# Both attentions: score maxima go from their SBUF tile straight to the query tile, one transfer a row

## The chip, the cores and the metric

The kernel runs on one core of a Trainium2 chip, as one launch. The metric is the device time in microseconds. A run has the five engines that the profile names: PE (TensorE) with its weight loads (PEld), DVE (VectorE), ACT (ScalarE), POOL (GpSimd) and SP (SyncE), which here only waits and issues DMA transfers.

## The reference

Two layers on x of 8 batches x 256 tokens x 256 features. Each has a cross attention to ctx_1024 and a mixture of experts, both with a residual:

```python
x = x + L0_xattn(layernorm(x), ctx, ctx, mask, ...)   # 16 heads of 16, masked softmax
x = x + L0_ffn(layernorm(x), ...)                     # 4 experts, top 1
x = x + L1_xattn(layernorm(x), ctx, ctx, ...)         # softmax in blocks of 64 x 64
x = x + L1_ffn(layernorm(x), ...)                     # 8 experts, top 2
```

In the first attention a softmax runs over all 256 keys. In the second, queries and keys are cut into blocks of 64; a softmax runs over the 64 keys of one block, and the results of the blocks are added up for each query. So the first has one maximum for each head and query, the second four.

## The kernel before, in words

attention() is called for both layers; `sparse` is true in the second. All five engines run their own instruction lists and meet only through semaphores. The loop steps() goes over the 8 batches, two to a turn of the hardware loop, with the first two and the last two written out.

A batch's queries and keys are projected, split into three bfloat16 parts each (parts), stored to DRAM and read back by SP's stack() in another layout: tile qs (a_qs in the profile) has 96 rows (6 slots of 16) of query parts by 16 heads by 256 queries, ks (a_ks) likewise. One matmul over these 96 rows gives a head's scores.

Scores are computed twice. scores_q (L901) gives them with queries on partitions, and VectorE takes the maximum of each (maximum, L714 or L722). TensorE turns the maxima (max_turn, L909); max_parts (L729, L731) writes them, negated, to tile mp (a_mp) as a bfloat16 high part and a rest: mp is 128 x 2 x 256, its partition is block x 16 + head, its middle index the part. NC is the number of blocks, 1 in the first attention and 4 in the second. scores_k (L921) computes the scores again with keys on partitions; its matmul runs over 96 + 2 x NC rows (one more in the first attention for unseen keys), of which the 2 x NC extra rows of qs are the maxima and those of ks marks of ones. So the score arrives in PSUM with its maximum subtracted, ScalarE takes the exponential (L629), and outputs (L948) multiplies by the values.

The maxima must move from 16 x NC partitions of mp to 2 x NC partitions of qs, each row being all heads by all queries (8 KB). That is SP's max_rows (L410): NC stores of 16 KB to the DRAM tensor maxima (L416), a wait for them, one read into rows 96 and up of qs (L418). TensorE waits for it at the first scores_k of a batch (L915).

What sets the order around this: SP's list for a turn is load (the context tile of batch i+2, L386), the second half of stack() for batch i+1 (12 transfers of 64 KB, L407), store_parts (L396) and the first half of stack() for batch i+2, then max_rows for batch i+1. It goes strictly in this order. TensorE's list for batch i begins with scores_q of the first heads of batch i+1, then scores_k of head 0 of batch i (which needs the rows), turn_x and turn_c for batch i+2 (transposes of the tokens and of the context tile, L849), and so on through the 16 heads; max_turn for batch i+1 comes at head 10 or 11. VectorE's max_parts follows one head later. Batches alternate between two tiles of qs and ks.

Of the kernel before, what the change touches and what calls it, by code (L numbers as in the profile page):

```python
# [18 lines left out]
BF16 = mybir.dt.bfloat16  # L19
# [8 lines left out]
B, S, D = 8, 256, 256  # L28
H, DK = 16, 16
# [4 lines left out]
NBLK = S // BLOCK  # L34
# [3 lines left out]
SROWS = SLOTS * DK  # L38
# [241 lines left out]
def attention(nc, c, ins, layer):  # L280
    sparse = layer == 1
    NC = NBLK if sparse else 1
    MR = 2 * NC
    FALL = SROWS + MR
# [5 lines left out]
    with ExitStack() as st:  # L290
        def sb(name, shape, dt):
# [8 lines left out]
        qs = [sb(f"qs{p}", [P, H, S], BF16) for p in range(2)]  # L300
# [6 lines left out]
        mp, marks = sb("mp", [P, 2, S], BF16), sb("marks", [P, S], BF16)  # L307
        oT = [sb(f"oT{p}", [P, OUTS, S], F32) for p in range(2)]
        names = ("cst eps root rstd stat var xn xT_ps xT cT_ps cT q_ps qf k_ps kf v_ps v q_hi q_rest q_mid q_parts k_hi k_rest "
                 "k_mid k_parts stack_lo stack_hi s_ps max mT_ps m_step m_parts m_rows st_ps exp p o_ps o_step o y_ps y mark kmark "  # L310
                 "q_sent k_sent m_sent")
        if sparse:
            times = sb("times", [P, 512], F32)
            names += " times o_out rec mzero"
# [5 lines left out]
        else:  # L320
            rec = sb("rec", [P, S], F32)
            counts = [sb(f"counts{p}", [P, KT * S], I32) for p in range(2)]
# [3 lines left out]
        s = sems(nc, f"a{layer}", names)  # L326
# [34 lines left out]
        def later(b, first=1):  # L361

            return not isinstance(b, int) or b >= first
# [13 lines left out]
        @block.sync  # L377
        def _(sp):
            def counts(*values):

                return [v if isinstance(v, int) else sp.to_reg(v) for v in values]

            def load(b, p):
                if later(b, 2):
                    sp.wait_ge(s["cT_ps"], b - 1)
                sp.dma_start(ctx_sb[p][:, :, :], ctx[bass.ds(b, 1), :, :].rearrange("o (t p) d -> p (o t) d", p=P)  # L386
                             ).then_inc(s["ctx"][p], 16)

            def store_parts(b):
                left, ready = counts(STACKED * b, b + 1)  # L390
                if later(b):
                    sp.wait_ge(s["stack_lo"], left)
                    sp.wait_ge(s["stack_hi"], left)
                for n, (split, stored) in enumerate((("q_parts", "q_sent"), ("k_parts", "k_sent"))):
                    sp.wait_ge(s[split], ready)
                    sp.dma_start(c.parts_dram[n].rearrange("a (t p) q -> p a t q", p=P), parts[n][:, :, :, :]).then_inc(s[stored], 16)  # L396

            def stack(b, p, half):

                read, sent = counts(H * (b - 2) + (half + 1) * H // 2, 16 * (b + 1))  # L400
                heads, done = slice(half * H // 2, (half + 1) * H // 2), s["stack_hi" if half else "stack_lo"]
                if later(b, 2):
                    sp.wait_ge(s["st_ps"], read)
                for n, (dst, order, stored) in enumerate(((qs[p], Q_PART, "q_sent"), (ks[p], K_PART, "k_sent"))):
                    sp.wait_ge(s[stored], sent)
                    for slot, part in enumerate(order):
                        sp.dma_start(dst[slot * DK:(slot + 1) * DK, heads, :],  # L407
                                     c.parts_dram[n, part].rearrange("(h d) q -> d h q", d=DK)[:, heads, :]).then_inc(done, 16)

            def max_rows(b, p):  # L410
                ready, left, sent = counts(b + 1, 16 * b, 16 * NC * (b + 1))
                sp.wait_ge(s["m_parts"], ready)
                if later(b):
                    sp.wait_ge(s["m_rows"], left)
                for n in range(NC):
                    sp.dma_start(c.max_dram[n].rearrange("a h q -> h a q"), mp[n * H:(n + 1) * H, :, :]).then_inc(s["m_sent"], 16)  # L416
                sp.wait_ge(s["m_sent"], sent)
                sp.dma_start(qs[p][SROWS:FALL, :, :], c.max_dram[0:NC].rearrange("n a h q -> (n a) h q")).then_inc(s["m_rows"], 16)  # L418

            for b in range(2):  # L420
                load(b, b)
            sp.wait_ge(s["mark"], 3 if sparse else 2)
            for p in range(2):
                sp.dma_start(ks[p][SROWS:FALL, :, :], marks[SROWS:FALL, :].unsqueeze(1).broadcast_to([MR, H, S])
                             ).then_inc(s["kmark"], 16)
                if not sparse:
                    sp.dma_start(qs[p][FALL:KROWS, :, :], fall.unsqueeze(1).broadcast_to([1, H, S])
                                 ).then_inc(s["kmark"], 16)
            store_parts(0)
            stack(0, 0, 0)  # L430
            stack(0, 0, 1)
            store_parts(1)
            stack(1, 1, 0)
            max_rows(0, 0)
            for i, p, has_max, has_prep in steps(sp):
                if has_prep:
                    load(i + 2, p)
                if has_max:
                    stack(i + 1, 1 - p, 1)
                if has_prep:  # L440
                    store_parts(i + 2)
                    stack(i + 2, p, 0)
                if has_max:
                    max_rows(i + 1, 1 - p)
# [214 lines left out]
        def _(dve):  # L659
# [64 lines left out]
            def max_parts(b):  # L724
                dve.wait_ge(s["mT_ps"], b + 1)
                if later(b):
                    dve.wait_ge(s["m_sent"], 16 * NC * b)
                n = NC * H
                nc.vector.tensor_scalar(mp[0:n, 0, :], M1[0:n, 0:S], -1.0, None, ALU.mult).then_inc(s["m_step"], 1)  # L729
                dve.wait_ge(s["m_step"], b + 1)  # L730
                nc.vector.scalar_tensor_tensor(mp[0:n, 1, :], M1[0:n, 0:S], -1.0, mp[0:n, 0, :], ALU.mult, ALU.subtract  # L731
                                               ).then_inc(s["m_parts"], 1)
# [49 lines left out]
            if sparse:  # L782
                dve.wait_ge(s["mzero"], 1)

                for t in range(KT):
                    for r in range(NBLK):
                        q = slice(t * S + r * BLOCK, t * S + (r + 1) * BLOCK)
# [57 lines left out]
        def _(pe):  # L845
# [66 lines left out]
            def scores_k(b, p, n):  # L912

                if n == 0:
                    pe.wait_ge(s["m_rows"], 16 * (b + 1))  # L915
                    if not sparse:
                        pe.wait_ge(s["fall"][p], 8 * (b - p) + 16)
                if later(b) or n >= 2:
                    pe.wait_ge(s["p" if sparse else "exp"], H * b + n - 1)
                for t in range(KT):  # L920
                    op = nc.tensor.matmul(ps_st[:, n % 2, t * S:(t + 1) * S], ks[p][0:KROWS, head(n), t * P:(t + 1) * P],  # L921
                                          qs[p][0:KROWS, head(n), :], start=True, stop=True)
                op.then_inc(s["st_ps"], 1)
# [635 lines left out]
def program(nc, ins, out):  # L1559
    c = Core()  # L1560
    c.out = out
    c.parts_dram = nc.dram_tensor("parts", [2, 3, D, S], BF16, kind="Internal").ap()
    c.unseen_dram = nc.dram_tensor("unseen_keys", [B, S], BF16, kind="Internal").ap()
    c.max_dram = nc.dram_tensor("maxima", [NBLK, 2, H, S], BF16, kind="Internal").ap()
    with ExitStack() as st:
        def sb(name, shape, dt=F32):
            return st.enter_context(nc.sbuf_tensor(name, shape, dt))
# [40 lines left out]
```

## Time and profile before

| What | Value |
|---|---|
| Time, median of 3 runs | 1087.38 us (1086.91 to 1087.67) |
| Span of the profiled execution (first to last instruction) | 1086.2 us |
| PE busy | 805.1 us, 74% |
| PEld busy | 607.3 us, 56% |
| DVE busy | 658.5 us, 61% |
| ACT busy | 454.5 us, 42% |
| POOL busy | 439.4 us, 40% |
| Granted TensorE clock, mean | 0.859 of full speed |

The time of the profiled execution on its own isn't given apart from its span; the runs' median is 1.2 us above that span. The first attention runs from about 37 to 320 us, the second from about 543 to 820 us; the mixtures lie between and behind. A row of a timeline gives the start and the duration in us, the engine, the line of kernel.py, the operation with its tiles, and in brackets how long the engine stood still before it and who released it. The granted clock is 1.00 at 2.4 GHz and 0.50 at 1.2 GHz.

### The profile page before, as it was taken

The numbers are of one execution on the slowest core, as the hardware profiler recorded it, in microseconds if no ns is written. First come the engines' busy times: TensorE is split into PE (matmuls) and PEld (weight loads), VectorE is DVE, ScalarE is ACT, GpSimd is POOL, SyncE is SP. The second block draws the span as 40 slices with busy tenths as digits, with TensorE's granted clock in tenths as the row PEclk, the third lists the DMA queues.
The fourth block names the chain that finished last, engine by engine and source line by source line (L and its number), as shares of the span: only waits on it lengthen the run. The fifth ranks groups of instructions, "written<-read, shape, count | busy, mean of one in ns | idle before, by whom it ended". The sixth has DMA issues, their size and how long they took to land. (4 is left out here: it accounts for less than half of the span.)

```text
span 1086.2 us, 19597 instructions
## 1 busy us (share of the span) xinstructions
PE 805.1 (74%) x6105; PEld 607.3 (56%) x6107; DVE 658.5 (61%) x1702; ACT 454.5 (42%) x744; POOL 439.4 (40%) x416
## 2 busy tenths in 40 slices
PE   2667877878785589999266789889885449999900
PEld 1424544555443589999243556656554449999800
DVE  4477788888957612222425798979976752323358
ACT  4414434444341254444041666656562125555421
POOL 1005566656892022221040354545453035555434
PEclk9868899999996589999775998989996569999955
DMA  6054445344411111110236544544312102222251
GB/s 184 22 146 130 100 87 138 99 117 105 119 41 40 58 40 34 39 38 26 87 85 129 138 127 118 140 117 135 100 45 69 58 29 69 72 68 72 59 182 60
DMA packets 126242, 95.73 MB, mean 88 GB/s; under 512 B 14325, under 2 KB 119061, under 8 KB 125974
## 3 DMA queue, kind: packets, MB, share of 16 engines
q1 hardware_dynamic: 104454, 60.30, 21.9%
q10 hardware_dynamic: 16160, 19.47, 5.5%
q0 software_dynamic: 5568, 15.21, 4.6%
q8 instruction: 31, 0.51, 0.2%
q14 instruction: 29, 0.24, 0.1%
HBM read 67.62 MB, written 27.14 MB: 87 GB/s over the span
## 5 line engine op out<-in xcount | busy, mean ns | idle before, releaser
L629 ACT ACTIVATE a_pt<-ps 128x512 f32<-128x512 f32 x256 | 144.9, 598 | 216.3 <-PE ps L921 200.2
L463 POOL TENSOR_TENSOR a_pt<-a_pt,a_counts 128x512 int32<-128x512 int32 x128 | 166.8, 1326 | 124.7 <-ACT a_pt L629 124.2
L1509 PE MATMUL ps<-f_xsT,f_w 128*128 128x128 f32 x1232 | 150.4, 279 | 0.0
L901 PE MATMUL ps<-a_ks,a_qs 96*128 96x256 bf16 x512 | 99.9, 306 | 63.3 <-DVE a_m L714 42.5
L1509 PEld LDWEIGHTS ps<-f_xsT,f_w 128*128 128x128 f32 x1232 | 145.8, 196 | 0.1
L1538 PE MATMUL ps<-w,f_hT 128*128 x616 | 142.8, 380 | 1.6 <-DVE f_y L1387 1.6
L1380 DVE TENSOR_TENSOR f_hT<-ps,f_b 128x512 f32<-128x512 f32 (+1 forms) x58 | 50.2, 866 | 136.5 <-PE ps L1509 136.5
L1178 POOL DMA_INDIRECT results<-f_y,f_target x58 | 57.4, 989 | 161.3 <-DVE f_y L1387 161.3
L1538 PEld LDWEIGHTS ps<-w,f_hT 128*128 128x128 f32 x616 | 112.6, 190 | 15.3 <-issue 2.4
L921 PE MATMUL ps<-a_qs,a_ks 99*128 99x256 bf16 (+1 forms) x512 | 97.3, 285 | 27.9 <-DMA a_qs<-maxima 17.0
L751 DVE RECIPROCAL a_sums<-a_sums 128x128 f32<-128x128 f32 x128 | 112.8, 918 | 6.6 <-ACT a_out L583 6.6
L722 DVE TENSOR_REDUCE a_m<-ps 128x8 f32<-128x512 f32 x128 | 81.3, 677 | 55.9 <-PE ps L901 54.7
L714 DVE CUSTOM_DVE_ANT_0 ps<-ps,a_floor 128x256 f32<-128x256 f32 x256 | 100.3, 452 | 16.7 <-issue 16.6
L901 PEld LDWEIGHTS ps<-a_ks,a_qs 96*128 96x128 bf16 x512 | 42.5, 104 | 117.7 <-DVE a_m L714 64.1
L1165 POOL DMA_INDIRECT f_xs<-normed,f_source x58 | 60.0, 1035 | 107.0 <-DVE f_source L1373 81.0
L1224 ACT COPY f_w<-w 128x1024 f32 (+1 forms) x58 | 76.6, 1325 | 28.4 <-issue 18.4
L921 PEld LDWEIGHTS ps<-a_qs,a_ks 99*128 99x128 bf16 (+1 forms) x512 | 46.0, 101 | 64.7 <-ACT a_pt L629 21.9
L1234 ACT ACTIVATE f_hT<-f_hT 128x512 f32<-128x512 f32 (+1 forms) x58 | 44.6, 770 | 86.1 <-DVE f_hT L1380 86.1
L1387 DVE TENSOR_TENSOR f_y<-ps,f_b 128x256 f32<-128x256 f32 x58 | 24.6, 425 | 88.1 <-PE ps L1538 88.1
L948 PE MATMUL ps<-a_pt,a_vz 128*32 128x256 f32 x1024 | 70.2, 393 | 4.7 <-POOL a_pt L463 3.4
L948 PE MATMUL ps<-a_pt,den_ones 128*32 128x256 f32 x1024 | 70.3, 393 | 0.0
L471 POOL TENSOR_TENSOR a_sums<-a_sums,a_times 128x256 f32<-128x256 f32 x32 | 23.3, 728 | 106.1 <-DVE a_sums L751 105.9
(221 smaller groups left out, 1246.4 us busy)
## 6 DMA issues: line engine op xcount, KB each, us to landing
w<-in_L_ffn_W ACTq DMA_DIRECT2D x32, 512.0 KB, 3.9
parts<-a_parts SPq DMA_DIRECT2D x32, 384.0 KB, 3.0
a_qs<-parts SPq DMA_DIRECT2D x192, 64.0 KB, 2.9
a_ks<-parts SPq DMA_DIRECT2D x192, 64.0 KB, 2.8
w<-results SPq DMA_DIRECT2D x12, 512.0 KB, 6.3
a_ctx<-in_ctx SPq DMA_DIRECT2D x16, 256.0 KB, 3.2
normed<-f_xn SPq DMA_DIRECT2D x8, 512.0 KB, 2.9
x<-in_x ACTq DMA_DIRECT2D x1, 2048.0 KB, 17.6
```

The source lines that it names most:

```text
L463: nc.gpsimd.tensor_tensor(bits, bits, counts[p][:, :], ALU.mult).then_inc(s["p"], 1)
L629: nc.scalar.activation(pt[:, n % PB, :], ps_st[:, n % 2, :], ACT.Exp).then_inc(s["p" if sparse else "exp"], 1)
L714: op = nc.vector.tensor_tensor_reduce(out=scores, in0=scores, scale=1.0, scalar=-2 * NEG, op0=ALU.add, op1=ALU.max, in1=floor[:, t, :], ac ...
L722: nc.vector.tensor_reduce(dst, src, AX.X, ALU.max).then_inc(s["max"], 1)
L751: nc.vector.reciprocal(quarter, quarter).then_inc(s["rec"], 1)
L901: op = nc.tensor.matmul(ps_s[:, n % 2, t * S:(t + 1) * S], qs[p][0:SROWS, head(n), t * P:(t + 1) * P], ks[p][0:SROWS, head(n), :], start=T ...
L921: op = nc.tensor.matmul(ps_st[:, n % 2, t * S:(t + 1) * S], ks[p][0:KROWS, head(n), t * P:(t + 1) * P], qs[p][0:KROWS, head(n), :], start= ...
L948: op = nc.tensor.matmul(out, lhs, rhs, start=start, stop=stop, tile_position=(0, 32 * g), skip_group_check=not sparse)
L1165: nc.gpsimd.indirect_dma_start(out=xs[p][:, :], out_offset=None, in_=xn_dram[:, :], in_offset=bass.IndirectOffsetOnAxis(ap=source[:, j:j + ...
L1224: nc.scalar.copy(w1[p][:, :], c.w1[:, bass.ds(e * (KT * F), KT * F)]).then_inc(s["w1"], 1)
L1509: op = nc.tensor.matmul(ps_h[p][:, f * P:(f + 1) * P], w1[p][:, k * F + f * P:k * F + (f + 1) * P], xsT[p][:, k, :], start=k == 0, stop=k ...
L1538: op = nc.tensor.matmul(ps_y, hT[p][:, f, :], c.w2[:, bass.ds(e * (FT * D) + f * D, D)], start=f == 0, stop=f == FT - 1)
```

## The change

max_rows no longer goes through DRAM. For each part a and each block n it issues one transfer of 16 partitions of mp (512 bytes each) to one row of qs: two transfers in the first attention, eight in the second. The transfers of the high part wait for its own instruction (m_step), those of the rest for m_parts. SP no longer waits for a transfer to land here. In place of the wait for the row transfer of the batch before, SP waits until scores_k has read the tile's rows two batches earlier (st_ps). max_parts waits for the rows of the batch before instead of its stores, TensorE for 32 x NC instead of 16 counts a batch. The DRAM tensor and the semaphore m_sent are gone.

```diff
             def max_rows(b, p):
-                ready, left, sent = counts(b + 1, 16 * b, 16 * NC * (b + 1))
-                sp.wait_ge(s["m_parts"], ready)
-                if later(b):
-                    sp.wait_ge(s["m_rows"], left)
-                for n in range(NC):
-                    sp.dma_start(c.max_dram[n].rearrange("a h q -> h a q"), mp[n * H:(n + 1) * H, :, :]).then_inc(s["m_sent"], 16)
-                sp.wait_ge(s["m_sent"], sent)
-                sp.dma_start(qs[p][SROWS:FALL, :, :], c.max_dram[0:NC].rearrange("n a h q -> (n a) h q")).then_inc(s["m_rows"], 16)
+                step, ready, read = counts(b + 1, b + 1, H * (b - 1))
+                if later(b, 2):
+                    sp.wait_ge(s["st_ps"], read)
+                for a, (split, at) in enumerate((("m_step", step), ("m_parts", ready))):
+                    sp.wait_ge(s[split], at)
+                    for n in range(NC):
+                        row = SROWS + 2 * n + a
+                        sp.dma_start(qs[p][row:row + 1, :, :], mp[n * H:(n + 1) * H, a, :]).then_inc(s["m_rows"], 16)
...
             def max_parts(b):
                 dve.wait_ge(s["mT_ps"], b + 1)
                 if later(b):
-                    dve.wait_ge(s["m_sent"], 16 * NC * b)
+                    dve.wait_ge(s["m_rows"], 32 * NC * b)
...
                 if n == 0:
-                    pe.wait_ge(s["m_rows"], 16 * (b + 1))
+                    pe.wait_ge(s["m_rows"], 32 * NC * (b + 1))
```

## Rows read from the trace of the kernel before

**Rows 1.** Waits between engines: us in total, times, longest us.
```profile
PE ps L921 <- DMA a_qs<-maxima: 17.0, 9, 3.9
```

**Rows 2.** Waits of SP's queue, same columns.
```profile
SPq L418 <- DMA maxima<-a_mp: 30.6, 16, 3.0
```

**Rows 3.** Timeline of PE, first attention, one batch's end.
```profile
151.81 0.39 PE L901 MATMUL ps<-a_ks,a_qs 96*128 96x256 bf16 x2 [3.27 <-DVE a_m L714]
```

**Rows 4.** Timeline of PE, second attention: first scores_k and turn_c of batches.
```profile
590.97 0.61 PE L921 MATMUL ps<-a_qs,a_ks 104*128 104x256 bf16 x2 [2.87 <-DMA a_qs<-maxima]
...
592.22 1.06 PE L849 MATMUL ps<-ident,a_ctx 128*128 128x128 f32 x4
...
620.05 0.61 PE L921 MATMUL ps<-a_qs,a_ks 104*128 104x256 bf16 x2 [3.92 <-DMA a_qs<-maxima]
...
649.84 0.39 PE L921 MATMUL ps<-a_qs,a_ks 104*128 104x256 bf16 x2 [2.13 <-DMA a_qs<-maxima]
...
651.12 1.11 PE L849 MATMUL ps<-ident,a_ctx 128*128 128x128 f32 x4 [0.36 <-DMA a_ctx<-in_ctx]
...
682.03 0.39 PE L921 MATMUL ps<-a_qs,a_ks 104*128 104x256 bf16 x2 [2.34 <-DMA a_qs<-maxima]
...
711.32 0.39 PE L921 MATMUL ps<-a_qs,a_ks 104*128 104x256 bf16 x2 [2.50 <-DMA a_qs<-maxima]
...
712.98 1.11 PE L849 MATMUL ps<-ident,a_ctx 128*128 128x128 f32 x4 [0.72 <-DMA a_ctx<-in_ctx]
...
742.03 0.39 PE L921 MATMUL ps<-a_qs,a_ks 104*128 104x256 bf16 x2 [0.69 <-DMA a_qs<-maxima]
...
743.65 0.66 PE L849 MATMUL ps<-ident,a_ctx 128*128 128x128 f32 x4 [0.69 <-DMA a_ctx<-in_ctx]
```

**Rows 5.** Timeline of SP's queue: hand-overs of both attentions (duration is that of the issue).
```profile
148.16 0.24 SPq L418 DMA_DIRECT2D a_qs<-maxima  x1
...
585.04 1.83 SPq L416 DMA_DIRECT2D maxima<-a_mp  x4
...
613.03 2.91 SPq L416 DMA_DIRECT2D maxima<-a_mp  x4
...
642.90 1.71 SPq L416 DMA_DIRECT2D maxima<-a_mp  x4
...
674.87 1.70 SPq L416 DMA_DIRECT2D maxima<-a_mp  x4
...
701.04 2.79 SPq L407 DMA_DIRECT2D a_ks<-parts  x6
704.01 1.70 SPq L416 DMA_DIRECT2D maxima<-a_mp  x4
708.73 0.28 SPq L418 DMA_DIRECT2D a_qs<-maxima  x1
709.73 0.41 SPq L386 DMA_DIRECT2D a_ctx<-in_ctx  x1
...
736.53 1.70 SPq L416 DMA_DIRECT2D maxima<-a_mp  x4
```

**Rows 6.** Timeline of DVE, second attention, batch 4.
```profile
703.56 0.42 DVE L731 SCALAR_TENSOR_TENSOR a_mp<-ps,a_mp 64x256 bf16<-64x256 f32 x1
```

**Rows 7.** Stretches: length, busy us of PE, PEld, DVE, ACT, POOL, PEclk, DMA share, GB/s.
```profile
652.00:657.00 5.00, 5.00 (x18) 3.70 (x16) 2.15 (x3) 1.18 (x2) 0.00 (x0) 0.50 0.30 84
713.00:718.00 5.00, 5.00 (x17) 4.09 (x18) 2.15 (x3) 1.18 (x2) 0.00 (x0) 0.50 0.46 110
```

**Rows 8.** Tile maxima: issue ns min/median/max, first and last start; us to landing.
```profile
L416 SPq DMA_DIRECT2D maxima<-a_mp x40: 302/423/1397, 80.4 to 791.0; - x40
...
DMA to landing us min/median/max: 1.4/1.9/3.4
```

**Rows 9.** Tile a_mp: issue ns min/median/max of transfers from it.
```profile
L427 SPq DMA_DIRECT2D a_qs<-a_mp x2: 542/578/613, 39.6 to 41.0; - x2
```

**Rows 10.** Tile a_ctx: us from issue to landing.
```profile
DMA to landing us min/median/max: 2.7/3.2/3.9
```

More of the change, by code:

```diff
@@ L310, in attention @@
                  "k_mid k_parts stack_lo stack_hi s_ps max mT_ps m_step m_parts m_rows st_ps exp p o_ps o_step o y_ps y mark kmark "
-                 "q_sent k_sent m_sent")
+                 "q_sent k_sent")
         if sparse:
@@ L1563, in program @@
     c.unseen_dram = nc.dram_tensor("unseen_keys", [B, S], BF16, kind="Internal").ap()
-    c.max_dram = nc.dram_tensor("maxima", [NBLK, 2, H, S], BF16, kind="Internal").ap()
     with ExitStack() as st:
```

## The prediction, made before the result was known

> **What bounds the kernel now.** I read the sum of waits first, because the change touches one hand-over between engines and not an engine's load. TensorE stands still for the tile that the change feeds, a_qs from the DRAM tensor maxima, for 17.0 us in 9 waits [rows 1]; SP's queue stands still for the store ahead of it for 30.6 us in 16 waits, one per batch and layer [rows 2]. Next I asked where these waits lie, in the order of time. In the first attention TensorE stops at the end of each batch for VectorE's running maxima (3.27 us at 151.81) and not for the rows [rows 3]; of the 17.0 us only about 0.4 lie there, at its last batch. All the rest lies in the second attention, whose eight batches I call 0 to 7: each time, TensorE has nothing to do until the rows land, from 0.69 us (at 742.03) to 3.92 us (at 620.05) [rows 4].
>
> The path that the change cuts is seen best in SP's queue for batch 4 [rows 5]. VectorE's second max_parts instruction (L731, 0.42 us) ends at 703.98 [rows 6]; SP has issued twelve transfers of stack() until 703.83 and starts the four stores of max_rows at 704.01, T0 in what follows. They are issued in 1.70 us, SP waits until 708.73 for them to land, issues the read back, and then, at 709.73, the next context tile. TensorE goes on at 711.32 [rows 4], that is T0 + 7.3. The same distance is 5.9 for batch 0, 7.0, 6.9 and 7.2 for batches 1 to 3, and 5.5 for batch 5 (both views, subtracting); I take batches 6 and 7, which aren't shown, as 5.5.
>
> This distance is on the path that sets the end. From the restart in batch 3 (682.03) to the next T0 (704.01) pass 22.0 us, in which TensorE waits for little; then 7.3 us of hand-over follow, and this loop of 29.3 us is the whole period. A microsecond less in the hand-over should shorten the period as far as nothing else comes in its place.
>
> Two other things hang on the same queue. The context tile that turn_c needs is issued behind max_rows: TensorE waits for it at 651.12, 712.98 and 743.65 [rows 4]. And the granted clock falls to 0.50 (1.2 GHz) behind the idle time of batches 2 and 4: it is 0.50 over 652 to 657 and over 713 to 718 [rows 7]. Behind the shorter stops of batch 5 it stays up: turn_c's four transposes take 0.66 us there, where they take 1.11 in batches 2 and 4 [rows 4]. This shows in the distance from a restart to the next T0: 25.0 us from 649.84 and 25.2 from 711.32, against 22.0 from 682.03, though batch 3 had 2.34 us of idle time and kept its clock [rows 4, 5].
>
> **The change part by part.** *Removed:* the stores to DRAM, SP's wait for them, the read back, and SP's wait for the read back of the batch before. *Added:* in the first attention two transfers of 8 KB per batch, in the second eight, each from 16 partitions of a_mp to one partition of a_qs.
>
> Their issue: a store from the same tile took 423 ns (median of 40) [rows 8], so eight take 3.4 us. Bounds: its minimum of 302 gives 2.4, and L427, which also writes a single row of a_qs from a_mp, though by a broadcast, took 578 (542 to 613) [rows 9], 4.6 us. I take 423, since source, queue and the unbroadcast form are the same.
>
> Their landing: a store landed 1.9 us after its issue began, 1.4 to 3.4 [rows 8]; the read back of batch 4 took from 708.73 to 711.32, 2.6 us. The new transfer has the source of the one and the destination of the other, so both bound it; I take 1.9, as it moves the store's pieces of 512 B. The last of eight starts at T0 + 7 x 0.423 = T0 + 3.0, so the rows are there at T0 + 4.9 (4.0 to 6.4 over minimum issue with median landing and median issue with the longest landing).
>
> SP's new wait on st_ps asks for what stack() in front of it has already waited for, so it costs nothing; the context load and the other half of stack() are queued behind it. The first four transfers could start at m_step, before L731, but SP isn't free until 703.83: at most 0.2 us, not counted. VectorE's wait in max_parts moves from the stores of the batch before to its rows, which landed some 20 us earlier: nothing. The wait of TensorE is the same with another count.
>
> What is late next: the context tile. SP issues it at T0 + 3.4 + 0.3 (between the read back's end and this issue lay 0.72 in batch 4, less in others), and it lands 3.2 us after (median; 2.7 to 3.9) [rows 10], at T0 + 6.9. TensorE itself would be at turn_c 1.25 us after its restart (590.97 to 592.22), at T0 + 6.15. So turn_c starts at T0 + 6.9. It started at T0 + 7.2, 8.3, 8.2, 8.1, 9.0 and 7.1 in batches 0 to 5. (651.12, 712.98 and 743.65 less their T0; batches 1 and 3 by their restart and 1.25 or, at full clock, 0.9.) The gain is 0.3 + 1.4 + 1.3 + 1.2 + 2.1 + 0.2 = 6.5 us. Batches 6 and 7 load no context: 5.5 - 4.9 = 0.6 each. Together 7.7, and 0.4 for the last batch of the first attention. Its other batches are covered by VectorE's maxima: the read back issued at 148.16 [rows 5] has landed, with batch 4's 2.6 us, a microsecond before the wait that ends at 151.81. If that cover were gone, the shorter path there would be gain, not loss.
>
> The clock: behind batches 2 and 4 the idle time falls from 2.1 + 0.4 and 2.5 + 0.7 us to about 1.2 (the wait for turn_c's tile), below batch 5's 0.69 + 0.69, where the clock stayed at 2.4 GHz. So I expect both to keep it, and the 25.0 and 25.2 us to become 22.0: 3.0 + 3.2, less the 0.4 and 0.7 of context waits already counted, 5.1 us.
>
> The sum is 7.7 + 0.4 + 5.1 = 13.2 us. The profiled span is 1086.2 us and the runs' median 1087.4, so 1.2 lie around the span and stay: 1087.4 - 13.2 = 1074.2.
>
> **The rivals.** (a) *The clock stays low.* Batch 3 kept its clock with 2.34 us of idle time and batch 2 lost it with hardly more, so idle time alone doesn't decide. With one or both falls left: 1076.7 to 1079.3. Chance 0.20.
>
> (b) *The rows land late*, 3.4 us after issue as the slowest store: T0 + 6.4, turn_c at T0 + 7.6. Gains -0.4, 0.7, 0.6, 0.5, 1.4, -0.5, and -0.9 in each of the last two: 0.5, with the clock 3 to 6: 1081 to 1085. For it: four of eight hand-overs are slow now; against: what is slow in them is SP's wait for a store to DRAM, which goes. Chance 0.14.
>
> (c) *Nothing is won.* With 0.58 us per issue (L427) the context lands at T0 + 8.1, the gains are -0.9, 0.2, 0.1, 0, 0.9 and -1.0, the last rows at T0 + 6.0 lose 0.5 twice: 1.7 us lost, and about as much back from a clock that is kept once. 1086 to 1089. That the rows were off the path altogether would give the same, but TensorE's stops [rows 4] speak against it. Chance 0.11.
>
> (d) *Slower: eight issues instead of five hold up SP.* It turns at 8x + 3.5 = 8.0, x = 0.56 us per issue. At L427's longest, 0.613, the context lands at T0 + 8.4: -1.2, -0.1, -0.2, -0.3, 0.6, -1.3, the last two -0.7 each: -3.9. Batches 1 to 5 then stop as long as now and keep their clock falls: 1091. Against it: stack()'s transfers, no broadcasts either, take 2.79/6 = 0.465 each [rows 5]. Chance 0.10.
> The Trainium skill (DMA: Bandwidth & Descriptors, Rules for kernel authors) says to coalesce many small transfers, as under 64 KB one mostly pays overhead; that speaks for (d), since one of 64 KB and four of 16 KB become eight of 8 KB. Were its fixed 2.0 us (same page, Anatomy of one DMA) paid one after another, eight would be 16 us a batch, by estimate. The trace agrees only as to issue: stack()'s six are 0.465 us apart, so they overlap.
>
> **How the numbers follow.** My forecast, 1074.2, has 0.45; (a) 0.20, (b) 0.14, (c) 0.11, (d) 0.10. Faster by over 0.2% (2.2 us; about what a measurement can tell) are the forecast, (a) and (b): 0.79; the same 0.11; slower 0.10. The range: below, every term at its better end but the issue (rows landing at 1.4, context at 2.7, 0.9 back in batch 1's clock) adds some 4.5 us: 1069.5. Above, it takes in (b) and the lower edge of (c): 1086.5; beyond lie (d) and the rest of (c), under 0.2.
>
> **What would show it.** Per batch of the second attention eight issues of a_qs<-a_mp in about 3.4 us; TensorE's wait for them nearly gone in batches 2 to 4, and a wait for a_ctx of about 0.8 in its place; turn_c at T0 + 6.9; a clock of 1.00 where it was 0.50 behind batches 2 and 4; periods of about 28 us; the first attention as before. I am wrong if the issues take over 0.5 us, if the rows land over 2.6 us after issue, if VectorE's maxima end last at the restart, or if the clock falls at another place.

## The result: 1 % slower, and the profile after

The changed kernel takes 1098.08 us (median of 4 runs, 1095.77 to 1099.04), the kernel before 1087.14 beside it: a ratio of 1.0099, interval 1.0077 to 1.012. I had forecast 1074.2. The profiled execution has a span of 1096.9 us.

The order of reading is that of before. First the sum of waits, which answers to [rows 1]:

```profile
PE ps L921 <- DMA a_qs<-a_mp: 18.7, 8, 3.5
```

One wait is gone (9 before, 8 now; it is that of the first attention's last batch), and the eight of the second attention have grown in sum, from some 16.6 to 18.7 us. SP's wait for its own store [rows 2] is gone, as meant. Next the tile a_mp, which answers to [rows 8]: issues in ns (min/median/max, first and last start), and microseconds to landing.

```profile
L418 SPq DMA_DIRECT2D a_qs<-a_mp x80: 508/589/1607, 78.1 to 803.1; - x80
...
DMA to landing us min/median/max: 1.8/1.9/3.7
```

The landing is the 1.9 us that I took. The issue is not: 589 ns and not 423, above both my bounds (302 and 578), and one took 1607. SP's queue in the second attention shows what that makes, against [rows 5]:

```profile
582.95 5.00 SPq L418 DMA_DIRECT2D a_qs<-a_mp  x8
...
645.54 5.96 SPq L418 DMA_DIRECT2D a_qs<-a_mp  x8
651.88 0.41 SPq L386 DMA_DIRECT2D a_ctx<-in_ctx  x1
...
710.57 5.83 SPq L418 DMA_DIRECT2D a_qs<-a_mp  x8
717.11 0.41 SPq L386 DMA_DIRECT2D a_ctx<-in_ctx  x1
742.60 4.95 SPq L418 DMA_DIRECT2D a_qs<-a_mp  x8
```

Eight issues take 5.0 us where nothing disturbs them (batches 0, 5, 6: 4.93 to 5.00), 0.62 us from one to the next, and 5.56 to 5.96 in batches 1 to 4 and 7. The context tile leaves SP behind them, on average 5.8 us after T0, where it was 4.4. TensorE's rows against [rows 4]:

```profile
652.91 0.39 PE L921 MATMUL ps<-a_qs,a_ks 104*128 104x256 bf16 x2 [2.45 <-DMA a_qs<-a_mp]
...
655.10 0.93 PE L849 MATMUL ps<-ident,a_ctx 128*128 128x128 f32 x4 [1.33 <-DMA a_ctx<-in_ctx]
...
717.82 0.39 PE L921 MATMUL ps<-a_qs,a_ks 104*128 104x256 bf16 x2 [2.51 <-DMA a_qs<-a_mp]
...
720.53 1.11 PE L849 MATMUL ps<-ident,a_ctx 128*128 128x128 f32 x4 [1.85 <-DMA a_ctx<-in_ctx]
```

TensorE now stops twice in each of batches 0 to 5: for the rows (1.33 to 3.52 us) and, 1.9 to 2.7 us on, for the context tile (0.67 to 1.85). turn_c starts at T0 + 8.46, 8.90, 9.56, 9.45, 9.96 and 8.15 in batches 0 to 5; before it was 7.18, 8.27, 8.22, 8.06, 8.97 and 7.12. The clock is low behind turn_c in batch 1 for longer than before (0.50 over 622 to 627, where it had 0.88), and now also behind batches 3 and 5 (0.67 over 751 to 756), where it had stayed up. Stretches of the kernel after, columns as in [rows 7]:

```profile
622.00:627.00 5.00, 5.00 (x17) 4.09 (x18) 2.15 (x3) 1.18 (x2) 0.00 (x0) 0.50 0.45 115
...
689.00:694.00 5.00, 5.00 (x30) 3.49 (x32) 2.48 (x5) 1.31 (x3) 0.00 (x0) 0.61 0.27 45
```

Counted from the start of the second attention to TensorE's restart in batch 7, the kernel before takes 252.14 us and the changed one 264.09: 11.95 more, which is the whole difference of the profiled spans and some. The hand-overs (T0 to turn_c, or to the restart in batches 6 and 7) hold 8.8 of it, 6.66 in batches 0 to 5 and 0.59 and 1.54 in the last two. The rest, 3.2, lies between a hand-over and the next T0, with both signs (+2.67 behind batch 3, -1.48 behind batches 2 and 4), mostly by where the clock is low.

### The profile page after: what moved, and what is told of

Read it like the earlier page. It is cut to its first block and busy times, and to the rows that moved or that the text cites. A ratio compares the mean times of both kernels' runs of the same rounds, so it can differ in the third digit from the quotient of the medians.

```text
span 1096.9 us, 19622 instructions
## 1 busy us (share of the span) xinstructions
PE 807.1 (74%) x6106; PEld 609.2 (56%) x6107; DVE 659.2 (60%) x1702; ACT 454.0 (41%) x744; POOL 438.8 (40%) x416
## 5 line engine op out<-in xcount | busy, mean ns | idle before, releaser
L921 PE MATMUL ps<-a_qs,a_ks 99*128 99x256 bf16 (+1 forms) x512 | 96.6, 283 | 30.4 <-DMA a_qs<-a_mp 18.7
L921 PEld LDWEIGHTS ps<-a_qs,a_ks 99*128 99x128 bf16 (+1 forms) x512 | 45.8, 101 | 65.5 <-ACT a_pt L629 22.2
```

## The experiments

### Where the loss lies

**One attention each.** Two kernels make the change in one attention only and keep the way through DRAM in the other (below, that with the change in the first; the other has `if sparse`). The expectation of the first calls two theories M (the issue price and the queue behind it) and R2 (nothing in the first attention).

```diff
-            def max_rows(b, p):
+            if not sparse:
+                def max_rows(b, p):
...
+            else:
+                def max_rows(b, p):
+                    ready, left, sent = counts(b + 1, 16 * b, 16 * NC * (b + 1))
...
+                    sp.dma_start(qs[p][SROWS:FALL, :, :], c.max_dram[0:NC].rearrange("n a h q -> (n a) h q")).then_inc(s["m_rows"], 16)
```

> The change in the first attention alone (2 transfers a batch there); the second keeps the way through DRAM. Theory M (the loss is SP's queue in the second attention: eight issues about 0.62 us apart, the context tile behind them): the first attention gains what the second's start shows, some 2 us, so 1084 to 1086, and turn_c of the second attention stands as in the kernel before. Rival R1 (a direct row transfer is as dear on SP's queue in the first attention too, and costs wherever it stands): 1087 or more. Rival R2 (the gain at the first attention is chance between executions): the same as before within 1 us.

Measured: 1087.94 us, ratio 1.0002 (0.998 to 1.0023). The first attention neither gains nor loses, as R2 says; M had 1084 to 1086. The start of the second attention differs between kernels whose first attention is the same (543.18 before, 540.43 with the change in the second alone), so a gain read off one pair of traces there means nothing.

> The change in the second attention alone (8 transfers a batch there). Theory M: the whole loss and no gain from the first attention: 1099 to 1101, issues of 0.59 us as in the changed kernel, context waits of 0.7 to 1.9 us at turn_c. Rival R1: part of the loss lies in the first attention, so 1093 to 1097.

Measured: 1096.99 us, ratio 1.0104 (1.0059 to 1.0149). Against the kernel before, run beside it, this is the whole loss (1.0099), and it lies in the second attention, where a batch has eight transfers and not two. The time itself is just under R1's upper end and below M's range, and the interval is wide enough for some tenths of a per cent either way.

**The context tile ahead of the rows.** In the changed kernel SP issues the context tile's load before max_rows and not behind it.

```diff
-            max_rows(0, 0)
...
+                max_rows(i, p)
...
-                if has_max:
-                    max_rows(i + 1, 1 - p)
```

> The changed kernel with the load of the context tile issued ahead of max_rows in SP's list instead of behind it, in both attentions. Theory M with the context tile as what ends last: the waits of turn_c (7.6 us over six batches) go, the rows come 0.45 us later in each of six batches (2.7 us), so some 5 us less than the changed kernel, and some of the clock falls with it: 1088 to 1093. Rival R5 (the rows end last; the wait for the context tile is only their shadow): 1098 to 1101.

Measured: 1091.74 us, ratio 1.0035 (1.0016 to 1.0053). TensorE, batch 2:

```profile
652.87 0.39 PE L919 MATMUL ps<-a_qs,a_ks 104*128 104x256 bf16 x2 [2.88 <-DMA a_qs<-a_mp]
...
653.56 0.60 PE L847 MATMUL ps<-ident,a_ctx 128*128 128x128 f32 x4
```

The second stop is gone and turn_c follows the rows at once. The waits for the rows sum to 22.2 us now, for they are issued later by one load. 0.0064 of the ratio, some 7 us, was the context tile queued behind eight issues; the other 4 us go with the rows, the only wait left at the start of a batch (22.2 us where the kernel before has 17.0).

**Eight stores.** The kernel before, with each of its four stores cut in two, so that the DRAM path has eight issues of the size of the new ones.

```diff
-                    sp.dma_start(c.max_dram[n].rearrange("a h q -> h a q"), mp[n * H:(n + 1) * H, :, :]).then_inc(s["m_sent"], 16)
+                    for a in range(2):
+                        sp.dma_start(c.max_dram[n, a], mp[n * H:(n + 1) * H, a, :]).then_inc(s["m_sent"], 16)
```

> The kernel before, with each store to DRAM cut in two, one per part: 8 stores of 8 KB and one read back a batch in the second attention, 2 and one in the first. No single-row transfer. Theory M (number of issues on SP's queue ahead of the rows and the context tile): 4 more issues of 0.42 us in each of eight batches, 13.6 us in all, less where the wait for the stores hides them, and more where the clock falls: 1094 to 1106. Rival R7 (single-row transfers are what is slow, the count of issues hides under the wait for the stores): 1085 to 1091.

Measured: 1103.02 us, ratio 1.0134 (1.0116 to 1.0152). SP's queue, batches 4 and 5:

```profile
711.70 4.34 SPq L417 DMA_DIRECT2D maxima<-a_mp  x8
717.21 0.27 SPq L419 DMA_DIRECT2D a_qs<-maxima  x1
...
745.12 3.56 SPq L417 DMA_DIRECT2D maxima<-a_mp  x8
```

A store is still 420 ns (median), and doubling their count alone costs at least as much as the whole change did (the intervals overlap a little). What counts is the issues ahead of the rows and of the context tile.

### How many transfers

Four kernels put the rows in another order: first the high parts of all blocks, then the rests, with the marks of the keys set to match. Partitions of a_mp that lie together then go to rows that lie together, and one transfer can carry two or four blocks.

```diff
-                    for n in range(NC):
-                        row = SROWS + 2 * n + a
-                        sp.dma_start(qs[p][row:row + 1, :, :], mp[n * H:(n + 1) * H, a, :]).then_inc(s["m_rows"], 16)
+                    row = SROWS + NC * a
+                    sp.dma_start(qs[p][row:row + NC, :, :], mp[0:NC * H, a, :]).then_inc(s["m_rows"], 16)
...
-                for n, (base, sign) in enumerate(((0, -2), (1, 2))):
+                for n, base in enumerate((0, -NBLK)):
...
+                    nc.gpsimd.affine_select(out=rows, in_=rows, compare_op=ALU.not_equal, fill=1.0, base=base,
+                                            pattern=[[-1, NBLK], [0, BLOCK]], channel_multiplier=1).then_inc(s["mark"], 1)
```

**Two transfers** (the diff above):

> The changed kernel with the extra rows of the second attention ordered by part and then block (marks ordered likewise), so that each part goes in one transfer of 64 partitions to 4 rows: 2 instead of 8 transfers a batch, the same bytes and pieces. Theory M (price by issue): 2 x 0.62 = 1.2 us of issue, rows at T0 + 2.6, context tile at T0 + 4.8; both earlier than TensorE and VectorE get there, so the idle time before scores_k of 0.7 to 3.9 us goes, and the clock falls with it: 1067 to 1075. Rival R3 (the price is set by the pieces of 512 bytes, 16 for 0.62 us, not by the transfer): 2 x 2.4 us of issue, no better than eight transfers: 1095 to 1099. Rival R4 (the landing of a row transfer grows with its size and bounds): rows at T0 + 4 to 5, 1078 to 1086.

**Two, with the context tile ahead of them** (both edits):

> The two-transfer kernel with the context tile issued ahead of the rows. Theory M with VectorE's normalised tokens as what ends last at the start of a batch once the queue is short: no gain, 1070 to 1074. Rival R8 (the context tile is still what ends last): 1064 to 1069.

**Four**, of two blocks each, in the second attention:

```diff
+                PER = 2 if sparse else 1
...
+                    for n in range(0, NC, PER):
+                        row = SROWS + NC * a + n
+                        sp.dma_start(qs[p][row:row + PER, :, :], mp[n * H:(n + PER) * H, a, :]).then_inc(s["m_rows"], 16)
```

> The two-transfer kernel with each part of the second attention cut in two: 4 transfers a batch of 32 partitions to 2 rows. Theory M (price by issue, 0.6 us each): rows issued by T0 + 2.4, context tile at T0 + 6.1 to 6.4, about where VectorE lets TensorE come anyway, so 1072 to 1078, on a line between two (1071.7) and eight transfers (1098) that is flat at its lower end. Rival R3 (price by pieces, which are the same in all three): as with two or as with eight, not between. Rival R6 (two rows at a time land later, as fewer engines carry them): over 1080.

**Six**: two for the high parts, four for the rests (PER is (2, 1)).

> The two-transfer kernel with the high parts in 2 transfers of two rows and the rests in 4 of one row: 6 transfers a batch, about 3.7 us of issue, which is near the 3.4 us that the forecast took for eight. Theory M (only the price of an issue was mis-sized in the forecast; the rest of its sum holds): rows at T0 + 5.0, context tile issued at T0 + 3.9, turn_c at T0 + 7.2, the clock kept in most batches: 1073 to 1080. Rival R9 (the step from four transfers, 1070.5, to eight, 1098, isn't the price but a queue that fills behind some number of transfers, or single-row transfers as such): 1085 or more.

Measured, with the changed kernel as the first line (issue: median of one, and of all in batch 5):

| transfers per batch | time, us | ratio to before (interval) | one issue | all, batch 5 |
|---|---|---|---|---|
| 8 | 1098.08 | 1.0099 (1.0077 to 1.012) | 589 ns | 4.95 us |
| 6 | 1087.31 | 0.9995 (0.9972 to 1.0018) | 589 ns | 3.87 us |
| 4 | 1070.53 | 0.9832 (0.9816 to 0.9849) | 611 ns | 2.62 us |
| 2 | 1071.72 | 0.986 (0.9824 to 0.9895) | 560 ns | 1.18 us |
| 2, context ahead | 1071.51 | 0.985 (0.9833 to 0.9867) | | |

A wider transfer costs SP hardly more than a narrow one. Four came out below the range expected (1072 to 1078), and not between two and eight but level with two; two, with and without the context tile ahead, came out as expected. With four the queue is short enough; SP, then TensorE, batch 4:

```profile
696.79 2.60 SPq L419 DMA_DIRECT2D a_qs<-a_mp  x4
700.00 0.41 SPq L386 DMA_DIRECT2D a_ctx<-in_ctx  x1
```

```profile
701.58 0.39 PE L922 MATMUL ps<-a_qs,a_ks 104*128 104x256 bf16 x2
702.69 0.66 PE L850 MATMUL ps<-ident,a_xn 128*128 128x128 f32 x4 [0.73 <-DVE a_xn L665]
703.28 0.65 PE L850 MATMUL ps<-ident,a_ctx 128*128 128x128 f32 x4
```

TensorE stands still neither for rows nor for the context tile, only 0.73 us for VectorE's normalised input, and the clock is full over the whole period, which becomes 27.4 us:

```profile
700.00:727.00 27.00, 25.32 (x239) 17.20 (x234) 25.74 (x39) 17.97 (x34) 15.38 (x16) 1.00 0.51 138
```

So the path without DRAM does gain, 15 to 18 us, if it is issued in four or two pieces; and moving the context tile ahead of two adds nothing, as it is no longer waited for. These versions beat both kernels. The Trainium skill (DMA: Bandwidth & Descriptors, Rules for kernel authors) says to coalesce small transfers; the order of the table agrees down to four, and two are no better than four.

Six missed: five issues before and six shorter hand-overs after should have given 1073 to 1080. SP's and TensorE's rows of batches 1 and 5 say why not:

```profile
612.24 4.88 SPq L419 DMA_DIRECT2D a_qs<-a_mp  x6
...
736.22 3.87 SPq L419 DMA_DIRECT2D a_qs<-a_mp  x6
```

```profile
618.45 0.39 PE L922 MATMUL ps<-a_qs,a_ks 104*128 104x256 bf16 x2 [2.96 <-DMA a_qs<-a_mp]
...
620.66 1.11 PE L850 MATMUL ps<-ident,a_ctx 128*128 128x128 f32 x4 [1.38 <-DMA a_ctx<-in_ctx]
```

In batches 0, 5, 6 and 7 six take 3.82 to 3.90 us, as counted; in batches 1 to 4 they take 4.38 to 5.21, and turn_c is at T0 + 7.7 to 9.2. One issue in each of these batches is 0.5 to 1.1 us longer. That is the same group of batches that was slow in the kernel before.

### What sets the price of an issue

Two kernels with two wide transfers add transfers behind max_rows in the first attention, where the rows are covered; they write places that nothing reads.

```diff
+                if not sparse:
+                    sp.dma_start(mp[64:64 + H, 0, :], mp[0:H, 0, :]).then_inc(s["m_rows"], 16)
+                    sp.dma_start(c.price_dram, mp[0:H, 0, :]).then_inc(s["m_rows"], 16)
+                    sp.dma_start(qs[p][KROWS:KROWS + 1, 0:B, :], c.unseen_dram).then_inc(s["m_rows"], 16)
+                    sp.dma_start(mp[64:64 + B, 1, :], c.unseen_dram).then_inc(s["m_rows"], 16)
```

> The two-transfer kernel, with four more transfers behind the rows of each batch of the first attention, whose data nobody uses, to read the price of an issue: (1) 16 rows of a_mp to 16 other rows of a_mp, (2) the same 16 rows to a DRAM tensor, (3) 8 rows of the DRAM tensor unseen_keys, 512 bytes each, to a single row of a_qs, (4) the same 8 rows to 8 rows of a_mp. Theory S (both ends in SBUF is what makes an issue 0.5 to 0.6 us instead of 0.42): (1) 0.55 to 0.6, (2), (3) and (4) 0.4 to 0.45. Rival O (pieces that go to a single partition make it): (3) 0.55 to 0.6, the others 0.4 to 0.45. Rival Q (an issue is dear when the queue still works on the one before): all about 0.42 to 0.6, growing down the row.

```profile
214.15 1.15 SPq L417 DMA_DIRECT2D a_qs<-a_mp  x2
215.34 0.59 SPq L419 DMA_DIRECT2D a_mp<-a_mp  x1
215.97 0.66 SPq L420 DMA_DIRECT2D price<-a_mp  x1
216.68 0.28 SPq L421 DMA_DIRECT2D a_qs<-unseen_keys  x1
217.00 0.28 SPq L422 DMA_DIRECT2D a_mp<-unseen_keys  x1
```

That the destination lies on one partition is not the price: SBUF to SBUF over 16 partitions costs 0.59 as well, and a read from DRAM 0.28 into one partition or eight. But a store that cost 0.42 cost 0.64 (median) here. The second kernel changes the order: a read behind the rows, two stores, an SBUF-to-SBUF transfer, a read.

> The two-transfer kernel with five more transfers behind the rows of each batch of the first attention, data unused: (1) a read of 8 rows from DRAM to a_mp, right behind the direct rows, (2) and (3) two stores of 16 rows of a_mp to DRAM, (4) 16 rows of a_mp to other rows of a_mp, (5) a read from DRAM as in (1). Theory Q (an issue pays for the transfer in front of it: dear behind one that has both ends in SBUF): (1) and (5) 0.5 to 0.6 us, (2), (3) and (4) 0.28 to 0.45. Rival S (an issue pays for its own ends): (1) and (5) 0.28, (2) and (3) 0.42, (4) 0.59.

```profile
247.50 1.15 SPq L417 DMA_DIRECT2D a_qs<-a_mp  x2
248.69 0.48 SPq L419 DMA_DIRECT2D a_mp<-unseen_keys  x1
249.22 0.47 SPq L420 DMA_DIRECT2D price<-a_mp  x1
249.73 0.42 SPq L421 DMA_DIRECT2D price<-a_mp  x1
250.19 0.54 SPq L422 DMA_DIRECT2D a_mp<-a_mp  x1
250.77 0.48 SPq L423 DMA_DIRECT2D a_mp<-unseen_keys  x1
```

Neither S nor Q came out whole: both terms are there. The figures that follow are medians over the eight batches. A transfer has a price by its ends: read 0.28, store 0.42, SBUF to SBUF 0.54 (each behind a read or a store). And what follows an SBUF-to-SBUF transfer pays more: a read 0.48, a store 0.64, another of its kind 0.59.

### The long issue of batches 1 to 4

In the traces of the kernel before, the changed one and that with six, a packet of 16 KB on a queue of kind "instruction" moves within about 3 us behind T0 in each of batches 1 to 4, and in none of batches 0, 5 and 6; in batch 7 one moves 3.7 to 3.9 us behind T0 in the first two, where of these only the changed kernel is still issuing (5.79 us). DMA queues of the kernel after over 2 us of batch 1 (packets, MB, share of 16 engines):

```profile
q1 hardware_dynamic: 106, 0.03, 7.3%
q8 instruction: 1, 0.02, 3.3%
```

3.3% of 16 engines over 2 us are 1.06 us on one engine. Falling together is no cause, so seven kernels shift TensorE's code by small matmuls without a use ahead of its first instruction of the second attention.

```diff
+            if sparse:
+                for n in range(64):
+                    nc.tensor.matmul(M1[:, 0:32], c.ident[:, :], c.ident[:, 0:32], start=True, stop=True)
```

**64 in the kernel before:**

> The kernel before, with 64 small matmuls (32 columns, into a PSUM bank that the next instruction overwrites) ahead of TensorE's first instruction of the second attention, where TensorE waits 23 us for VectorE anyway. They do no work; they move all TensorE code behind them by 64 matmuls and 64 weight loads. Theory F: the long issues of b1 to b4 are instruction fetches of TensorE, one 16 KB packet every 256 of its instructions, and a batch here has some 244 matmuls and 243 loads, so the fetch falls on the same place of each of these batches, 2 us behind the first transfer of the rows. Moved by half a packet it falls elsewhere: the time from the first issue of the rows to turn_c becomes 7.1 to 7.3 us in b1 to b4 too (it was 8.27, 8.22, 8.06, 8.97), no issue of the rows is over 0.7 us, and the kernel takes 1076 to 1083 us (four hand-overs of about 1.1 us each and the clock falls behind them). Rival S, with which I predicted: the slow hand-overs are the store to DRAM; they stay, 1086 to 1090 us. Rival P: the fetch is that of another engine, the packets stay at their place behind the rows: 1086 to 1090 us.

**64 in the kernel with six:**

> The kernel with six transfers, with the same 64 small matmuls. F: six transfers take 3.8 to 3.9 us in b1 to b4 as in the other batches, turn_c begins 7.2 to 7.4 us after the first issue in all batches, the clock falls of b1, b2 and b4 are gone, 1072 to 1080 us. P, or that packet and stall only fall together: 4.4 to 5.2 us in b1 to b4 again, 1085 to 1089 us.

**128 in the kernel with six:**

> The kernel with six transfers, with 128 small matmuls: 256 TensorE instructions, a whole packet of 16 KB. F: the fetch comes back to the same place of each batch, so the stalls are there again (4.4 to 5.2 us in b1 to b4) and the time is 1084 to 1089 us, as without them. If only the delay of the start or the work added mattered, it would do at least what 64 do.

**64 in the changed kernel:**

> The changed kernel with the 64 small matmuls. F: eight transfers take 4.9 to 5.0 us in all batches (5.56 to 5.96 in b1 to b4 without them), turn_c begins 8.1 to 8.5 us after the first issue (8.90 to 9.96), the rows are still waited for (some 1.3 to 3 us); four hand-overs shorter by 0.5 to 1.5 us, some of it doubled by the clock: 1089 to 1095 us. Then eight issues alone still lose against the kernel before. P: 1096 to 1099 us.

Measured: 1111.11 us (ratio 1.0213, 1.0172 to 1.0254), 1111.57 (1.0224, 1.0169 to 1.0279), 1137.39 (1.0453, 1.0409 to 1.0496) and 1123.87 (1.0328, 1.0282 to 1.0373). All four expectations missed, for two reasons. The matmuls were not hidden: 64 of them leave 128 loads and 128 matmuls in the trace and delay the start by some 23 us. And 256 such rows are one whole packet: the queue q8 has 31 packets in the kernel before, 32 with 64 matmuls, 33 with 128 (the other instruction queue 29 in all). The kernel before with 64:

```profile
q8 instruction: 32, 0.52, 0.2%
q14 instruction: 29, 0.24, 0.1%
```

So these packets are TensorE's code. A batch has some 242 matmuls and as many loads between two T0, not quite two packets' worth, and in the kernel before two come to each of batches 2 to 4, 10 to 11 us ahead of T0 and 2.0 to 2.5 us behind it; none comes to batches 5 and 6. Those hand-overs fall into the second turn of TensorE's loop over two batches, which runs the code of the first turn again; that it isn't fetched again would fit, but no run tests it. All four shifts were whole packets; the stalls stayed (six took 4.40 to 4.97 us in batches 1 to 3 with 64; the 4.15 of batch 4 is what it takes without a long issue).

**Half a packet.** 32 matmuls of 32 rows, 64 loads and 64 matmuls in the trace; they end before the input that TensorE waits for there. (Both queues have one packet more with them, 32 and 30.)

```diff
+            if sparse:
+                for n in range(32):
+                    nc.tensor.matmul(M1[0:32, 0:32], c.ident[:, 0:32], c.ident[:, 0:32], start=True, stop=True)
```

In the kernel before:

> The kernel before with 32 small matmuls (32 rows, 32 columns; they do no work, and leave 64 loads and 64 matmuls in the trace) ahead of TensorE's first instruction of the second attention: half a packet of its code. The runs with 64 and 128 matmuls of this kind had 32 and 33 packets on the queue of the 16 KB packets against 31 without, so a packet holds 256 such records and is TensorE's code, and their paddings were one and two whole packets; there the fetches stayed at their place behind the rows and the stalls with them. Theory F (the fetch makes the long issue): half a packet moves the fetches away from the rows; first issue of the rows to turn_c is 7.1 to 7.3 us in b1 to b4 (8.27, 8.22, 8.06, 8.97 without), and the kernel takes 1078 to 1084 us, after a start that may be some 0 to 5 us later. Rival S (the store makes it): 8.1 to 9 us again, 1086 to 1092 us.

Measured: 1083.93 us, ratio 0.9962 (0.9937 to 0.9987). SP's queue in its batch 3, to be held against batch 4 of [rows 5]:

```profile
662.78 3.66 SPq L407 DMA_DIRECT2D a_qs<-parts  x6
...
669.46 1.70 SPq L416 DMA_DIRECT2D maxima<-a_mp  x4
672.29 0.28 SPq L418 DMA_DIRECT2D a_qs<-maxima  x1
```

The read back is issued 2.8 to 3.1 us behind T0 in all eight batches; without the shift it was 4.0, 4.3, 4.5 and 4.7 in batches 1 to 4. turn_c is at T0 + 7.23, 6.78, 6.69 and 7.19 there. The store to DRAM is the same. So the store was not what made these hand-overs slow: the packet was. The packet has not gone, though: it now meets stack() ahead of the rows, of which six take 3.71, 3.66 and 3.90 us in batches 2 to 4, where they took 2.71. That may be why the time gains no more than 0.4%.

In the kernel with six, and in the changed one:

> The kernel with six transfers, with the same 32 small matmuls. F: six transfers take 3.8 to 3.9 us in b1 to b4, turn_c begins 7.2 to 7.4 us after the first issue, no clock falls behind it, 1073 to 1081 us. If fetch and stall only fall together: 4.4 to 5.2 us again, 1085 to 1091 us.

> The changed kernel with the same 32 small matmuls. F: eight transfers take 4.9 to 5.0 us in b1 to b4 (5.56 to 5.96), turn_c begins 8.1 to 8.5 us after the first issue, 1089 to 1096 us: eight issues alone still lose. Otherwise 1097 to 1102 us.

Measured: 1090.24 us (ratio 1.0016, 1.0 to 1.0033) and 1100.42 (1.0094, 1.0061 to 1.0126). The issues came out as expected and the times did not: six is inside the rival's range (1085 to 1091), eight too (1097 to 1102). Six take 3.88 us in batches 1 to 3 and 4.16 in batch 4, eight take 4.94 to 5.09, and the longest issue of the changed kernel is 667 ns where it was 1607. But the stall has moved and not gone: SP's queue of the kernel with six, shifted:

```profile
667.31 4.04 SPq L407 DMA_DIRECT2D a_qs<-parts  x6
671.39 2.79 SPq L407 DMA_DIRECT2D a_ks<-parts  x6
674.29 3.88 SPq L419 DMA_DIRECT2D a_qs<-a_mp  x6
678.36 0.42 SPq L386 DMA_DIRECT2D a_ctx<-in_ctx  x1
```

The six of stack() ahead of the rows took 2.71 us without the shift and take 3.45, 4.04 and 3.64 now (batches 2 to 4; in the changed kernel 3.60, 3.98 and 4.12), so T0 comes later, and the four periods from batch 1 to batch 5 sum to 123.8 us where they were 124.0. The clock still falls behind these hand-overs, though turn_c is at T0 + 7.3 to 7.5 in batches 1 to 3 (8.3 in batch 4). In the changed kernel turn_c is at T0 + 8.41, 8.77, 8.91 and 9.18, where 8.1 to 8.5 was expected. The stretch behind batch 3:

```profile
681.63:693.00 11.37, 11.37 (x82) 8.71 (x83) 8.28 (x12) 6.16 (x11) 3.80 (x4) 0.85 0.37 111
```

TensorE had stood still 1.58 + 1.31 us ahead of it. In batch 5 of the kernel with six, with 0.29 + 0.64, the clock stayed at 1.00 over the 10.6 us behind turn_c.

A packet does not always cost. In the kernel with two transfers those of batches 1, 2 and 4 lengthen a read of stack() behind the hand-over (a_qs<-parts, 1.27 to 1.44 us where one takes some 0.43), and the periods stay at 26.7 to 27.4 us. In the kernel with four, packets move 1.8 to 2.7 us behind T0 of batches 1 to 4 too, and no issue is lengthened. So part of the step from six transfers to four, 17 us for two issues less in each of eight batches, may be that the rows are out of the packet's way; no run separates the two.

## Why the prediction was wrong, step by step

**Issue, 423 ns: wrong, and the first step that failed.** I took the store's price "since source, queue and the unbroadcast form are the same". The destination decides as well: SBUF to SBUF costs 0.59 behind another. Of the two ends that I had, the nearer row was L427 (578), which goes from a_mp to a_qs like the new transfers; I had put its price down to the broadcast. With 0.62 my own formula, 8x + 3.5, gives turn_c at T0 + 8.46, and batch 0 has 8.46, batch 5 8.15. So the step that failed is the size of this term: 8 x 0.62 = 5.0 us of SP's queue a batch, where I had 3.4.

**Landing, 1.9 us: right** for the last row of each batch, which decides; in the second attention rows beside a packet took up to 3.1 us. Right too was the condition that SP's new waits and VectorE's cost nothing.

**"What is slow in them is SP's wait for a store to DRAM, which goes": wrong, the second step.** The slow hand-overs of batches 1 to 4 were TensorE's instruction packets, in flight beside whatever SP issues then (half a packet of shift takes them away with the store in place). In the changed kernel they lengthen an issue. turn_c in batches 1 to 4 is 0.44, 1.10, 0.99 and 1.50 us beyond 8.46: 4.0 in sum. Shifted by half a packet it is -0.05, 0.31, 0.45 and 0.72 beyond: 1.4. So 2.6 go with the packets, and 1.4 stay with a context tile that is issued or lands later than I had it (in batch 4 0.7 us behind the rows, in batch 3 3.7 us to landing).

These terms add up to the hand-overs of batches 0 to 5. I had them shorter by 6.5 us and they are longer by 6.7: 13.1 apart (the unrounded gain was 6.4). The price is 6 x (8.46 - 6.9) - 0.3 (batch 5) = 9.1 of it, the packets 2.6, the later context tile 1.4. This is a sum of hand-overs; of the kernel's time no run shows a part that is the packets' alone, as a shift only moves them.

**The context tile behind the rows: right as a mechanism.** It ends last at turn_c in all six batches that load one, with waits of 0.67 to 1.85 us where I had 0.8. Putting it ahead gave back 7 us.

**The clock, 5.1 us: wrong, as a consequence.** It hung on short stops, and the stops grew: 2.45 + 1.33 us in batch 2 and 2.51 + 1.85 in batch 4. The 25.2 us from batch 4's restart to the next T0 became 24.8 and not 22.0, and the clock fell behind batches 3 and 5 besides. With two and four transfers, where the stops are nearly gone, the clock stays at 1.00 in the middle batches, so the step holds under its condition. Of the signs of being wrong that the prediction names, two came: issues over 0.5 us, and a clock that falls at another place.

**The first attention, 0.4 us:** its one wait is gone, but the time of that half alone is 1.0002.

**The rivals.** Beside (d) the prediction takes a fixed 2.0 us from the Trainium skill (DMA: Bandwidth & Descriptors, Anatomy of one DMA). That figure is given there for the path of GpSimd, and SP issues these transfers; no term of the sum uses it.

What came was (d): the eight issues hold up SP, and at 0.62 us an issue is dearer than the 0.56 at which I had gain turn into loss (no run tests that point). Its price of 0.613 was close, its time of 1091 too low by 7; 2.6 of these would be the packets of batches 1 to 4, which it too took to go with the store. I gave it 0.10 because stack()'s transfers take 0.465 each; these are reads from DRAM, and the price kernels show such reads to be cheaper than SBUF to SBUF. Reading which end of a transfer a row's price belongs to would have made (c) or (d) the likeliest.

Left open: why a packet of TensorE's code holds up SP's issue, which no run separates (the engine that carries it, or something the two share), and the 3.2 us between hand-overs, which I only read off the clock.

## What to carry to other kernels

Where a hand-over goes over a DMA queue, count the issues ahead of what is waited for, and what is queued behind them, each at the price of a row with the same two ends: taking a round trip through DRAM away can lose if it takes more issues to do so. Lay rows out so that one transfer carries several (here four in place of eight turned +1.0% into -1.7%). When some turns of a loop are slow and others not, look for what else moves in those turns before putting it down to the operation that waits.

## What the runs showed of the hardware that I had not expected

A small transfer costs SP 0.28 us to issue as a read from DRAM, 0.42 as a store and 0.54 from SBUF to SBUF, and right behind an SBUF-to-SBUF transfer 0.48, 0.64 and 0.59; 8 KB to one partition, 16 KB to two or 32 KB to four make little difference to it (589, 611 and 560 ns).

TensorE's instructions come by DMA in packets of 16 KB, one for 256 matmul and load rows (31 packets, 32 with 256 rows more, 33 with 512), and one can hold up the transfer that SP issues beside it: by 0.5 to 1.4 us in an issue of the kernels with six and eight (as they are and shifted by half a packet), by 1.2 to 1.9 us where the stores of the kernel before are in flight, by nothing in batches 1 to 4 of the kernel with four. Moved by half a packet, they hold up another. The Trainium skill (Runtime: NRT & Kernel Launch, Instruction fetch mechanics) has the same blocks of 16 KiB and 256 instructions and calls the cost of crossing one mostly hidden; here it is not hidden from SP's queue (1607 ns for an issue that otherwise takes 589).
